# A transformer block on one core: first input loaded first, the bias of v prepared early, zero matmuls in TensorE's early waits

### What does this kernel compute?

```python
# x: (16, 256, 128) float32; 16 heads of 8, 64 random features per head
x = x + layernorm(attn(layernorm(x)))          # eps 1e-5, over the last axis
x = x + layernorm(ffn(layernorm(x)))

# attn: qkv = x @ qkv_w.T + qkv_b, split by head
def favor_features(data, proj):                # proj (64, 8)
    dn = data / sqrt(8)
    comb = einsum("bhnd,md->bhnm", dn, proj) - 0.5 * sum(dn * dn, -1, keepdims=True)
    comb = comb - max(comb, -1, keepdims=True)
    return exp(comb) / sqrt(64) + 1e-6
kv  = einsum("bhnm,bhnv->bhmv", k_p, v)
out = einsum("bhnm,bhmv->bhnv", q_p, kv) / (einsum("bhnm,bhm->bhn", q_p, k_p.sum(2)) + 1e-6)
attn = merge_heads(out) @ proj_w.T + proj_b

# ffn: h = relu(x @ W_fc.T)**2 ; y = h @ W_proj.T ; then five steps of
mem = 0.9 * mem + y - (mem > 1) ; spk = mem > 1       # result: mean of spk
```

### What was edited?

The first batch of x is loaded ahead of `front`, and `masks` follows on the same queue. `rest` and `indicator` are issued by ScalarE once `front` has landed. The bias of v moves from the block `rest` to the block `masks`, and the two biases are split in two calls, that of v in step 0 and that of the projection in step 2. The centring of the other weights (TensorE) and their copies (ScalarE) come after the v products of step 1, where they came after the q and k products. `keep_busy(n)` issues n matmuls of a tile of zeros (128x512, bfloat16) into a part of PSUM that nothing reads: 11 ahead of the first weights, 4 behind them, and in steps 0, 1 and 2 there are 2, 8+4+2 and 8+8.

```diff
--- before.py
+++ after.py
@@ -29,8 +29,8 @@
 
 FRONT, FRONT_W = columns([("ident", 128), ("centre", 128), ("wqkv", 384), ("bq", 2)])
 MASKS, MASKS_W = columns([("head_mask", 2), ("copy_mask", 2), ("kv_mask", 128), ("den_eps", 1), ("pm", 64),
-                          ("bias_mask", 3), ("pick", 128)])
-REST, REST_W = columns([("bv", 128), ("bp_c", 128), ("bp", 128), ("wproj", 128), ("wfc", 512), ("wpr", 512)])
+                          ("bias_mask", 3), ("pick", 128), ("bv", 128)])
+REST, REST_W = columns([("bp_c", 128), ("bp", 128), ("wproj", 128), ("wfc", 512), ("wpr", 512)])
 
 
 XT = (4, 4)
...
@@ -305,8 +307,6 @@
         @block.sync
         def _(sp):
 
-            sp.dma_start(cst[:, :], front).then_inc(s_front, 16)
-
             @batch
             def load_x(b):
                 wait(sp, s_x1, 2 * upto(b - NX + 1))
...
@@ -353,10 +353,14 @@
                 sp.wait_ge(s_xo, b + 1)
                 sp.dma_start(out_v[b], xo[b % 2][:, :, :]).then_inc(s_store[b % 2], 16)
 
+            load_x(0)
+            sp.dma_start(cst[:, :], front).then_inc(s_front, 16)
+            sp.dma_start(msk[:, :], masks).then_inc(s_masks, 16)
             for t in range(STEPS):
                 store_lo(t - 2)
                 store_out(t - 9)
-                load_x(t)
+                if t > 0:
+                    load_x(t)
                 stack_hi(t - 2)
                 stack_lo(t - 2)
                 store_hi(t - 1)
...
@@ -460,24 +464,23 @@
         @block.scalar
         def _(act):
 
-            act.dma_start(msk[:, :], masks).then_inc(s_masks, 16)
+            wait(act, s_front, 16)
             act.dma_start(cst2[:, :], rest).then_inc(s_rest, 16)
             act.dma_start(ind[:, :], indicator).then_inc(s_ind, 16)
-            wait(act, s_front, 16)
             act.activation(bq[:, :], bq_raw, ACT.Copy, scale=SPLIT_SCALE).then_inc(s_wcopy, 1)
             act.activation(ident_bf[:, :], ident, ACT.Copy).then_inc(s_wcopy, 1)
             wait(act, s_wcentre, 1)
             act.activation(wqk_t[:, :, :], psum[3][:, 0:2 * P].rearrange("p (c d) -> p c d", c=2), ACT.Copy,
                            scale=SPLIT_SCALE).then_inc(s_wcopy, 1)
             act.activation(wv_t[:, :], psum[3][:, 2 * P:3 * P], ACT.Copy).then_inc(s_wcopy, 1)
+            wait(act, s_masks, 16)
+            act.activation(pick[:, :], pick_raw, ACT.Copy).then_inc(s_wcopy, 1)
 
             def other_weights():
                 wait(act, s_wcentre, 2)
                 act.activation(wfc_t[:, :, :], psum[3][:, 0:FC * P].rearrange("p (c d) -> p c d", c=FC),
                                ACT.Copy).then_inc(s_wcopy, 1)
                 act.activation(wp_t[:, :], psum[3][:, 512:512 + P], ACT.Copy).then_inc(s_wcopy, 1)
-                wait(act, s_masks, 16)
-                act.activation(pick[:, :], pick_raw, ACT.Copy).then_inc(s_wcopy, 1)
                 act.activation(bp_c, psum[3][:, 512 + P:512 + 2 * P], ACT.Copy).then_inc(s_wcopy, 1)
 
             @batch
...
@@ -603,8 +606,6 @@
 
             for t in range(STEPS):
                 copy_x_t(t - 1)
-                if t == 1:
-                    other_weights()
                 exp_k(t - 3, 0)
                 scale_y(t - 6)
                 add_kv_sum(t - 4)
...
@@ -618,6 +619,8 @@
                 square(t - 5)
                 exp_q(t - 3, 1)
                 copy_v(t - 1)
+                if t == 1:
+                    other_weights()
                 copy_kv(t - 3)
                 scale_x(t)
                 exp_q(t - 3, 0)
...
@@ -626,11 +629,18 @@
         @block.tensor
         def _(pe):
 
+            def keep_busy(n):
+
+                for _ in range(n):
+                    pe.matmul(psum[2][:, 512:1024], idle[:, 0:P], idle[:, :], start=True, stop=True)
+
+            wait(pe, s_warm, 1)
+            keep_busy(11)
             wait(pe, s_front, 16)
             pe.matmul(psum[3][:, 0:3 * P], centre, wqkv_raw, start=True, stop=True).then_inc(s_wcentre, 1)
 
             def other_weights():
-                wait(pe, s_wcopy, 4)
+                wait(pe, s_wcopy, 5)
                 wait(pe, s_rest, 16)
                 pe.matmul(psum[3][:, 0:FC * P], centre, wfc_raw, start=True, stop=True)
                 pe.matmul(psum[3][:, 512:512 + P], wproj_raw, centre, start=True, stop=True)
...
@@ -821,7 +832,7 @@
 
             @batch
             def projection(b):
-                wait(pe, s_wcopy, PREPARED)
+                wait(pe, s_bias, 14)
                 pe.wait_ge(s_attt_sb, b + 1)
                 wait(pe, s_attt_sb, upto(b + 1))
                 for t in range(NT):
...
@@ -863,10 +874,11 @@
                                        wpr_t[:, c, :], start=(c == 0), stop=(c == FC - 1))
                 mm.then_inc(s_y, 1)
 
+            keep_busy(4)
             for t in range(STEPS):
                 qk_products(t - 1)
                 if t == 1:
-                    other_weights()
+                    keep_busy(8)
                 k_parts_transpose(t - 3, 1)
                 x1_transposes(t - 5)
                 out_transposes(t - 4)
...
@@ -878,14 +890,23 @@
                 q_features_t(t - 3, 1)
                 projection(t - 4)
                 v_products(t - 1)
+                if t == 1:
+                    other_weights()
+                    keep_busy(4)
+                if t == 2:
+                    keep_busy(8)
                 k_features(t - 2, 0)
                 kv_transposes(t - 3)
                 q_features_t(t - 3, 0)
                 q_features(t - 2, 0)
+                if t == 2:
+                    keep_busy(8)
                 ffn_out(t - 5)
                 k_parts_transpose(t - 2, 0)
                 k_features(t - 2, 1)
                 x_transposes(t)
+                if t < 2:
+                    keep_busy(2)
                 k_subtraction(t - 2, 0)
                 q_features(t - 2, 1)
                 out_product(t - 3)
...
@@ -908,22 +929,22 @@
                 dve.scalar_tensor_tensor(pst[:, :], pf_lo[:, :, :].rearrange("p h m -> p (h m)"), copy_mask[:, 1:2],
                                          pst_a[:, :], ALU.mult, ALU.add).then_inc(s_pst, 1)
 
-            def bias_parts():
-
-                wait(dve, s_rest, 16)
-                wait(dve, s_wcopy, PREPARED)
-                dve.tensor_copy(bias_hi[:, :], bias_raw).then_inc(s_bias, 1)
-                wait(dve, s_bias, 1)
-                dve.tensor_tensor(bias_rem[:, :], bias_raw, bias_hi[:, :], ALU.subtract).then_inc(s_bias, 1)
-                wait(dve, s_bias, 2)
-                dve.tensor_copy(bias_mid[:, :], bias_rem[:, :]).then_inc(s_bias, 1)
-                dve.tensor_scalar(bias_1[:, :], bias_hi[:, :], bias_mask[:, 0:1], None, ALU.mult).then_inc(s_bias, 1)
-                wait(dve, s_bias, 4)
-                dve.tensor_tensor(bias_lo[:, :], bias_rem[:, :], bias_mid[:, :], ALU.subtract).then_inc(s_bias, 1)
-                dve.scalar_tensor_tensor(bias_2[:, :], bias_mid[:, :], bias_mask[:, 1:2], bias_1[:, :], ALU.mult,
+            def bias_parts(raw, half):
+
+                c = slice(half * D, (half + 1) * D)
+                first = 7 * half
+                dve.tensor_copy(bias_hi[:, c], raw).then_inc(s_bias, 1)
+                wait(dve, s_bias, first + 1)
+                dve.tensor_tensor(bias_rem[:, c], raw, bias_hi[:, c], ALU.subtract).then_inc(s_bias, 1)
+                wait(dve, s_bias, first + 2)
+                dve.tensor_copy(bias_mid[:, c], bias_rem[:, c]).then_inc(s_bias, 1)
+                dve.tensor_scalar(bias_1[:, c], bias_hi[:, c], bias_mask[:, 0:1], None, ALU.mult).then_inc(s_bias, 1)
+                wait(dve, s_bias, first + 4)
+                dve.tensor_tensor(bias_lo[:, c], bias_rem[:, c], bias_mid[:, c], ALU.subtract).then_inc(s_bias, 1)
+                dve.scalar_tensor_tensor(bias_2[:, c], bias_mid[:, c], bias_mask[:, 1:2], bias_1[:, c], ALU.mult,
                                          ALU.add).then_inc(s_bias, 1)
-                wait(dve, s_bias, 6)
-                dve.scalar_tensor_tensor(bias3[:, :], bias_lo[:, :], bias_mask[:, 2:3], bias_2[:, :], ALU.mult,
+                wait(dve, s_bias, first + 6)
+                dve.scalar_tensor_tensor(bias3[:, c], bias_lo[:, c], bias_mask[:, 2:3], bias_2[:, c], ALU.mult,
                                          ALU.add).then_inc(s_bias, 1)
 
             def stats(k, b, tiles):
...
@@ -1038,6 +1059,7 @@
                 dve.wait_ge(s_cnt, NUM_STEPS * (b + 1))
                 stats(3, b, [cnt[b % 2][0][:, t * D:(t + 1) * D] for t in range(NT)])
 
+            dve.memset(idle[:, :], 0.0).then_inc(s_warm, 1)
             for t in range(STEPS):
                 residual(t - 5)
                 max_k(t - 3, 1)
...
@@ -1045,11 +1067,13 @@
                 count_spikes(t - 6)
                 divide(t - 4)
                 low_parts(t - 1)
-                if t == 1:
-                    bias_parts()
                 stats_x(t)
                 if t == 0:
```

(10 more changed lines are left out.)

### What does the profiler show before the change?

One profiled execution on the slowest core, in us unless ns is written; L12 is line 12 of the kernel. 1 busy time (PEld: TensorE's weight loads), 2 busy tenths in 40 slices (PEclk: granted clock), 3 DMA queues, 4 the chain that ended last, 5 costly groups with the idle time before them and its releaser, 6 DMA issues.

```text
span 268.3 us, 7495 instructions
## 1 busy us (share of the span) xinstructions
PE 226.6 (84%) x2504; PEld 164.9 (61%) x2504; DVE 196.5 (73%) x589; ACT 178.7 (67%) x361; POOL 140.3 (52%) x402
## 2 busy tenths in 40 slices
PE   2245687979999999999999999999999989897730
PEld 0223445557777777777777777777777757575630
DVE  0323557586898989898989888888898887956621
ACT  2222356578787878787878797878787867674330
POOL 3101222244353848484848484848484747574654
PEclk9995559799999999999999999999999999999975
DMA  7103313213130313131423231322222130000010
GB/s 224 46 21 116 104 52 93 68 33 110 31 108 23 119 52 110 54 106 41 119 63 98 67 94 42 118 74 87 77 83 83 59 100 23 1 22 20 2 39 20
DMA packets 24165, 18.81 MB, mean 70 GB/s; under 512 B 3136, under 2 KB 23744, under 8 KB 24128
## 3 DMA queue, kind: packets, MB, share of 16 engines
q1 hardware_dynamic: 23696, 17.12, 21.1%
q10 hardware_dynamic: 432, 1.22, 1.5%
HBM read 12.03 MB, written 6.29 MB: 68 GB/s over the span
## 4 chain that ended last, share of the span: by engine, by line
PE 78%; DVE 7%; ACT 4%; issue 4%; DMA 3%; POOL 2%; POOLq 0%; SPq 0%; ACTq 0%
PE wide L862 11%; PE wide L850 11%; PE wide L655 8%; PE wide L680 6%; PE wide L797 6%; PE wide L774 6%; PE wide L730 4%; PE wide L760 3%; PE wide L670 3%; PE wide L830 3%; DMA xin<-in_x_dram 3%; PE wide L645 3%; PE wide L737 2%; PE wide L810 2%; DVE nmax_q L955 2%
## 5 line engine op out<-in xcount | busy, mean ns | idle before, releaser
L955 DVE TENSOR_REDUCE nmax_k<-wide 128x16 f32<-128x1024 f32 x32 | 39.2, 1224 | 14.5 <-PE wide L680 14.4
L386 POOL TENSOR_SCALAR var<-mv 128x2 f32<-128x2 f32 x64 | 15.6, 243 | 55.2 <-DVE mv L938 52.4
L955 DVE TENSOR_REDUCE nmax_q<-wide 128x16 f32<-128x1024 f32 x32 | 38.9, 1216 | 0.4 <-PE wide L680 0.4
L388 POOL TENSOR_TENSOR rstd<-var,neg_half 128x2 f32<-128x2 f32 x48 | 34.3, 714 | 4.0
L862 PE MATMUL wide<-cst,hsq 128*128 128x128 f32 x256 | 33.3, 284 | 2.2 <-ACT hsq L592 2.2
L541 ACT ACTIVATE eq_t<-wide 128x1024 f32<-128x1024 f32 x32 | 32.6, 1020 | 2.9 <-PE wide L737 2.9
L549 ACT ACTIVATE ek<-wide 128x1024 f32<-128x1024 f32 x32 | 32.9, 1028 | 2.4 <-PE wide L760 2.3
L862 PEld LDWEIGHTS wide<-cst,hsq 128*128 128x128 f32 x256 | 30.1, 193 | 4.4 <-ACT hsq L592 2.8
L850 PE MATMUL wide<-x_t,wfc_t 128*128 128x256 f32 x128 | 31.1, 386 | 0.6 <-ACT x_t L580 0.6
L427 POOL CAST parts_k<-nmax_k 128x16 bf16<-128x16 f32 x32 | 6.3, 197 | 45.8 <-DVE nmax_k L955 45.8
L1033 DVE SCALAR_TENSOR_TENSOR cnt<-y_sb,cnt 128x256 f32<-128x256 f32 x64 | 28.0, 437 | 2.2
(11 more groups left out here) (103 smaller groups left out, 489.9 us busy)
## 6 DMA issues: line engine op xcount, KB each, us to landing
stack<-parts_dram SPq DMA_DIRECT2D x128, 64.0 KB, 2.3
xin<-in_x_dram SPq DMA_DIRECT2D x16, 128.0 KB, 2.5
parts_dram<-hi SPq DMA_DIRECT2D x16, 128.0 KB, 1.8
parts_dram<-lo SPq DMA_DIRECT2D x16, 128.0 KB, 1.9
out_dram<-xo SPq DMA_DIRECT2D x16, 128.0 KB, 1.9
cst<-in_rest_dram ACTq DMA_DIRECT2D x1, 768.0 KB, 5.9
cst<-in_front_dram SPq DMA_DIRECT2D x1, 321.0 KB, 4.4
ind<-in_indicator_dram ACTq DMA_DIRECT2D x1, 256.0 KB, 6.4
```

Source lines behind the costliest of these rows:

```text
L388: pool.tensor_tensor(rstd[k][p][:, :], var[k][:, :], exponent[:, :], ALU.pow).then_inc(s_rstd[k], 1)
L955: dve.tensor_reduce(nm[:, t, :], w.rearrange("p (h m) -> p h m", h=H), AX_X, ALU.max, negate=True).then_inc(s_done[t], 1)
```

### How fast was the old version?

| | |
|---|---|
| median of 3 runs | 268.64 us (268.45 to 270.34) |
| profiled execution | 270.14 us, span 268.3 us |
| TensorE (PE) busy | 226.6 us, 84% |
| VectorE (DVE) busy | 196.5 us, 73% |
| ScalarE (ACT) busy | 178.7 us, 67% |
| GpSimd (POOL) busy | 140.3 us, 52% |
| mean granted TensorE clock | 0.937 |
| PE busy from 80 to 240 us | 156.41 of 160 us, clock 1.00 |

### What was predicted before the run?

TensorE was taken as busy nearly without a gap from about 60 us, so only the filling of the pipeline could win: 268.6 - 10 (start) - 2.5 (clock) + 1 (zero matmuls) = about 257 us, likely 252.5 to 261.5.

### Faster or slower?

The kernel now needs 2.9% less time.

The changed kernel takes 260.73 us (median of 4 runs, 258.95 to 260.9) against 268.54 us (266.66 to 270.34) for the kernel before. The ratio is 0.9705, 95% interval 0.9666 to 0.9743: 7.9 us, or 2.9%, faster. Where one trace and the runs could differ, times are taken from the ratios and the traces are read for when things start.

The account below looks back on a forecast made before the run.

Parts of the forecast that it names:

- The steady part does not change, and the lead reaches the end whole: From about 60 us TensorE is busy nearly without a gap at full clock; whatever filling the pipeline wins reaches the end.
- The start, 10 us to the first features: Pipeline filling: earlier x, bias off the chain, other weights later; first features near 19.5 us instead of 29.48, 10 us won.
- Nothing for the second half of the bias split: Filling of the pipeline: the bias leaves the chain (2.5 us); no cost was booked for the projection's half in step 2.
- The clock gives 2.5 us between 29 and 40 us: Chain matmuls there, some 5 us at half clock, lose about 2.5 us if zero matmuls hold the clock at full speed.
- About 1 us lost to zero matmuls in front of real work: On TensorE, zero matmuls still running when real work is ready cost about 1 us.
- The way to the other side: Clock stays at half; doubled zero matmuls of steps 1 and 2 and ScalarE's later start eat the lead: about 269 us.

### Why was the prediction right in its direction and its range, and what failed in it?

The main cause of the measured 7.9 us is an earlier filling of the pipeline: the first maximum of random features begins at 21.83 us instead of 30.14, 8.3 us sooner, and afterwards TensorE is the bound in both kernels (busy for 156.4 and 154.6 of the 160 us from 80 to 240), so the lead is carried to the end. The parts by measurement: with only the early split of v's bias and the later place of the other weights, the kernel took 264.54 us, 4.1 us under the kernel before, and its first maximum came 4.1 us sooner. With the new order of the loads added, still without zero matmuls, it took 263.05 us, and the maximum came another 2.8 us sooner (26.07 to 23.30). With the zero matmuls, which make the whole change, the maximum came another 1.5 us sooner (23.30 to 21.83). 4.1, 2.8 and 1.5 make the 8.3 but for rounding; in the measured times the three steps are 4.1, 2.2 and 1.6 us of the 7.9, by the ratios. Both parts of the 4.1 count: with only the split of v's bias put back to step 1 the maximum came 2.1 us later than in the changed kernel, and with only the other weights put back 1.7 us later, 0.7 of it clock. The part of the loads depends on when the old order delivers x: it is 2.8 us where x came at 8.1 us, and 1.0 us where it came at 6.4 (zero matmuls kept, 261.65 us).

**The steady part does not change, and the lead reaches the end whole.** Right. The lead was 10.2 us at the end of the fourth q and k products (50.23 to 40.01) and 10.2 us at the start of the last products (256.77 to 246.60). Only the last products differ, by 0.9 us of clock.

**The start, 10 us to the first features.** Right, to within 0.7 us. I put the first transposes at 8.5 to 9 us, the high parts near 11, the second transposes at 15 to 16 and the features at 19.5; they came at 8.15, 10.30, 15.55 and 19.92, 9.6 us sooner than before. That x would not set the start any more, but ScalarE, was right as well: x is there at 3 us and its scaling begins at 7.4, behind two transfers to issue (4.29 to 5.16 us), a table load and the copies of the weights. The Trainium skill gives such a table load about 1283 ns (ScalarE: Activation LUTs, What ACT_TABLE_LOAD costs), and the trace agrees with 1.28 us; before the change it ran at 2.12 us, hidden in ScalarE's wait for the front block until 5.12 us.

**Nothing for the second half of the bias split.** Wrong by omission. The prediction took the bias off the chain and forgot that the projection's half goes to VectorE in step 2, directly ahead of the first maximum. From the start of the first features to that of the maximum it took 0.66 us before (29.48 to 30.14) and 1.91 after (19.92 to 21.83), so the lead shrank from 9.6 to 8.3 us. With this half in step 1, where VectorE has nothing to do, the maximum began at 20.26 and the kernel took 258.5 us, 2.7 us under the change by the ratios. 1.6 of them are the maximum. In its trace the clock did not fall ahead of the first output product, which won 1.6 us more, but at the second one, which lost them again; the last products, 2.06 us instead of 3.44, are the rest.

**The clock gives 2.5 us between 29 and 40 us.** This is the step that failed. The zero matmuls did hold the clock up to the first features, but at 25.2 us it fell to half until 32, in the very stretch for which I had booked the gain: from the maximum to the first output product it took 16.05 us, against 16.3 before. In the four traces in which the clock did not fall there the stretch took 14.3 to 14.4 us: with eight more zero matmuls (14.3), with the projection's bias out of the way (14.4), with v's bias split one step later (14.35) and with the other weights in their old place (14.3). So the term was worth 1.9 us if it had come, not 2.5, and it brought 0.3. What made the clock fall is only in part known. Ahead of the fall TensorE had waited from 22.4 to 24.2 us, behind the last zero matmul, for the maxima that the bias had held up. With this wait filled or shortened the clock held, but with v's bias split later it held too, behind a wait of the same 1.87 us, and with the loads as before the change, behind a wait of 1.86 us, it fell 2.4 us after the wait and not 0.9 us. So the length of the wait does not decide it alone; what does stays open.

**About 1 us lost to zero matmuls in front of real work.** Not told apart by a run. The eight ahead of the first v products took 1.73 us of the chain at a place where leaving all zero matmuls out still lost 1.6 us in sum (263.05 us); eight more in step 2 cost nothing that shows (259.81 us).

**Sum.** 11.6 us were forecast, 7.9 came, inside the range but 3.7 us above the predicted time. The forecast had 10 + 2.5 - 1 = 11.5 us at the first output product; the traces show 8.6 there. The start gave 0.4 less, the bias ahead of the maximum took 1.25, the clock gave 0.3 instead of 2.5, and the 1 us booked against zero matmuls in the way did not come on top, for whatever they cost is inside the 9.6 us of the start: 11.5 - 0.4 - 1.25 - 2.2 + 1 = 8.6. The last products, slower by 0.9 us of clock in this trace, bring it to 7.7, near the 7.9 of the timed runs. The 1.6 us that the kernel before lost to one more fall are left out of this, as its traced execution was the longest of its four by 1.7 us.

**The way to the other side**, the clock at half in spite of the zero matmuls, happened in part, after the start, and cost 1.7 us there, not the 12 of that case.

### What carries over to other kernels?

At the start of a pipeline, ask of each engine's preparation which batch first needs it and give it to a wait ahead of that batch: splitting a bias in seven small operations on VectorE cost 2.1 us on the chain in one step (that of v in step 1), 1.6 in another (that of the projection in step 2), and nothing that shows in the idle stretch between 12.7 and 18.5 us (that of the projection in step 1). When an operation is taken off a chain, look where it lands, for the next chain may pass through there. Zero matmuls can pay in the first waits, 1.5 us here, but the clock can still fall behind the last of them. Shortening the wait there and filling it with eight more gave about the same, 1.5 and 1.3 us at the start of the last products, and one trace of each does not tell whether it was this that kept the clock up.

### What did the runs show of the hardware that was not expected?

**The clock row says 1.00 where TensorE still runs at half clock.** The kernel before, busy time by stretch:

```profile
10.00:12.00 2.00, 0.69 (x2) 0.29 (x2) 0.37 (x2) 1.02 (x3) 0.17 (x1) 1.00 0.00 0
```

In this stretch two transposes take 0.70 us, twice the 0.37 that the same pair takes at 45.53, although the row gives a granted clock of 1.00. The record of the clock in this trace begins only at 15.84 us, at 1.00, and in that of the changed kernel at 4.69; the row shows 1.00 for all that lies ahead. So at the start the durations tell the clock, and the row only from its first change: the kernel before ran at half not in three slices but, with one break from 15.8 to 19.3 us, from its first matmul to 39.7. The zero matmuls of the changed kernel show it too, in the timeline:

```profile
1.17 4.26 PE L635 MATMUL wide<-idle 128*128 128x512 bf16 x11 [1.17 <-DVE idle L1062]
```

and in the chain:

```profile
10.26 1.73 PE wide L635 x8
```

Eight take 1.73 us at full clock, 0.216 each; the first eleven took 4.26, 0.39 each, most of them ahead of 4.69 us.

**When the clock falls differs between executions whose work is alike.** The last products of the kernels with all zero matmuls took from 2.06 to 3.59 us. With v's bias split one step later the first maximum came 2.1 us later, but the output product only 0.4, because the clock did not fall in between, although TensorE waited there for 1.87 us in both kernels. The four timed executions of the changed kernel itself had mean granted clocks from 0.967 to 0.979, and the fastest (258.95 us) had the highest. The Trainium skill says that the point of transition varies from run to run of the same kernel (TensorE: Matmul & The Clock Gate, Part 1: The HAM clock gate), and these runs agree. The mean is no sure measure of the time, though: of 14 further executions of the kernel before, five had a mean of 0.984 and took 269.09 to 270.61 us, and nine had 0.944 to 0.95 and took 267.95 to 269.3. Why stays open.

**The same loads in the same order landed apart.** With the front block first, x landed at 8.24 and 8.09 us in two kernels (that before, and the one with only the biases and the other weights changed) and at 6.44 in a third (the changed kernel with the old loads). Why stays open.
